# Linear attention's inside-chunk scores: 16 full-array products replaced by 64 row-tile products in one block

## The chip, the cores and the metric

The kernel runs on the 8 cores of one Trainium2 chip. Each core computes one batch element of 512 tokens by 128 features, with no exchange between cores. The metric is device time of the slowest core, in microseconds.

## The reference, cut to what matters

The layer is `x + LinearAttention(LN(x)) + MoEAttention(LN(x))`. The second branch (routed q, k and v projections, causal softmax attention, expert output projection) surrounds the change in every engine's order but isn't edited. The edited part is the linear attention, with 16 heads of 8 features:

```python
q = elu(xn @ Wq + bq) + 1.0 ; k = elu(xn @ Wk + bk) + 1.0 ; v = xn @ Wv + bv
# for each token i, per head:
s = s + outer(k_i, v_i) ; z = z + k_i
value_i = (q_i @ s) / (q_i . z + 1e-6)
out = values @ Wo + bo
```

The kernel does this by chunks of 32 tokens: scores `k . q` inside a chunk, masked to the past, are multiplied by v; what earlier chunks contribute comes from summed states.

## The kernel before, in words

512 tokens are 4 tiles of 128 (i), each of 4 chunks of 32 (j), so NC = 16 chunks (c). `q_t` and `k_t` hold the activated queries and keys, features on the 128 partitions, tokens along the row. The 16 heads are 4 head groups (n) of 4 places (s): rows 32n to 32n+31 are the features of group n.

`k_places` (L846 on VectorE, L520 on ScalarE) holds for each chunk four copies of the keys, each masked to the 8 rows of one place. `q_groups` (L852 on VectorE, L527 on ScalarE, after a zeroing at L682) holds for each chunk the queries spread block-diagonally: the rows of group n are put only into the columns of group n, all else is zero. So one matmul per chunk (L1211) with `k_places` as 128x128 weights and `q_groups` as the 128x128 moving operand gives the scores of all 16 heads of the chunk. Tile i's four chunks fill PSUM bank `score_ps[i]`, in the order c_ps, d_ps, b_ps, a_ps. VectorE multiplies a bank by the causal pattern into `scores` (mask_scores, L872). Then `chunk_states(i)` (L1117 to L1119 with 32, 64 and 96 rows) may write state sums into the same bank, and `mask_prefix(i)` (L880) reads them out. The same banks then serve the softmax branch: `k_transpose` (L1312), `q_transpose` (L1305), `soft_scores` (L1325, L1327), whose operands VectorE finishes in `q_low` (L919) and `k_low_part` (L924).

Interleaved with all of this run the 32 expert blocks `y(i, p)` (L1117 to L1119, 384 columns), which rotate over three banks and are read by VectorE (`y_add`, L895 and L899) or ScalarE (`y_scale`, L573), with sums on GpSimd (L396, L402). `y_finish` (L915) puts the two partial sums of a tile together for `qkv`. `sim_spread` (L1151) is a small early matmul with a 16-row, 128-column f32 weight. `la_within` (L1276) multiplies the masked scores by `v_blocks` in column tiles of 32. `keep_weights` (L554) starts the DMA chain that ends in `rw_spread`, which `mix` (L945) reads.

Every engine's order is written out by hand in the kernel; engines meet only at semaphores. TensorE's order around the change is

```python
y(2, 1) ; linear_scores(0) ; linear_scores(1) ; y(2, 2)
chunk_states(0) ; chunk_states(1) ; y(2, 3) ; y(2, 4)
linear_scores(2) ; k_transpose(0) ; y(2, 5) ; y(2, 6) ; q_transpose(0)
y(2, 7) ; chunk_states(2) ; linear_scores(3) ; q_transpose(1)
y(3, 0) ; soft_scores(0) ; y(3, 1) ; k_transpose(1) ; chunk_states(3)
```

VectorE runs `y_add(0,6)`, `group_q(2)`, `y_add(1,0)`, ... `y_add(1,6)`, `group_q(3)`, `place_k(3)`, `y_add(2,0)`, `y_sum_v(1)`, `mask_scores(0)`, `mask_scores(1)`, `y_add(2,2)`, `mask_prefix(0)`, `mask_prefix(1)`, `y_finish(0)`, `y_add(2,4)`, `mask_scores(2)`, and so on.

Of the kernel before, what the change touches and what calls it, by code (L numbers as in the profile page):

```python
# [9 lines left out]
ALU = mybir.AluOpType  # L10
ACT = mybir.ActivationFunctionType
AX = mybir.AxisListType

P = 128
# [8 lines left out]
def build(nc, x_in, gate_in, lin_in, w3_in, out_in, out):  # L23
# [4 lines left out]
    C = 32  # L28
    CT = P // C
    NC = T // C  # L30
    H, M = 16, 8
    G = 4
# [20 lines left out]
    with ctx:  # L53
        def sb(name, shape, dt=F32):
            return ctx.enter_context(nc.sbuf_tensor(name, shape, dt))

        def sem(name):
            return ctx.enter_context(nc.semaphore(name))
# [8 lines left out]
        sim, gates, bqk, ident, past, place_mask = (gate_pack[:, a:b] for a, b in zip(cuts, cuts[1:]))  # L67
# [58 lines left out]
        q_t = sb("q_t", [P, T])  # L126
        k_t = sb("k_t", [P, T])
        k_places = sb("k_places", [P, NC, S4, C])
        q_groups = sb("q_groups", [P, NC, G, C])
        k_tok_hi = sb("k_tok_hi", [P, NT, D], F16)  # L130
# [5 lines left out]
        scores = sb("scores", [P, NT, CT, G, C])  # L136
# [42 lines left out]
        score_ps = (c_ps, d_ps, b_ps, a_ps)  # L179
# [68 lines left out]
        elu_parts = sem("elu_parts")  # L248
        q_ready = sem("q_ready")
# [3 lines left out]
        v_spread = sem("v_spread")  # L253
        groups_v = sem("groups_v")
        groups_s = sem("groups_s")
        places_v = sem("places_v")
# [45 lines left out]
        def tile(t, i):  # L302
            return t[:, i * P:(i + 1) * P]
# [174 lines left out]
        def _(act):  # L478
# [43 lines left out]

            def group_q(n):

                act.wait_ge(q_ready, 1)
                rows = slice(C * n, C * n + C)
                a_.activation(q_groups[rows, :, n, :], q_t[rows, :].rearrange("p (c t) -> p c t", t=C),  # L527
                              ACT.Copy).then_inc(groups_s, 1)

            def spread_v(s, j):  # L530
# [98 lines left out]
            place_k(0)  # L629
            y_scale(1, 3)  # L630
            group_q(0)
            group_q(1)
            y_scale(1, 5)
# [46 lines left out]
        def _(dve):  # L680
            v = nc.vector
            v.memset(q_groups[:, :, :, :], 0.0)  # L682
            v.memset(logits[:, :, E:E + 1], 0.0)
# [164 lines left out]

            def group_q(n):
                dve.wait_ge(q_ready, 1)  # L850
                rows = slice(C * n, C * n + C)
                v.tensor_copy(q_groups[rows, :, n, :], q_t[rows, :].rearrange("p (c t) -> p c t", t=C))\  # L852
                 .then_inc(groups_v, 1)

            def values():
# [13 lines left out]
            def mask_scores(n):  # L869

                dve.wait_ge(score_ready, n + 1)
                v.tensor_tensor(scores[:, n, :, :, :].rearrange("p j g t -> p (j g) t"),  # L872
                                score_ps[n][:, :].rearrange("p (c t) -> p c t", t=C),
                                past.unsqueeze(1).broadcast_to([P, CT * G, C]), ALU.mult).then_inc(score_masked, 1)

# [163 lines left out]
            y_add(0, 6)  # L1039
            group_q(2)  # L1040
            y_add(1, 0)
# [6 lines left out]
            y_add(1, 6)  # L1048
            group_q(3)
            place_k(3)  # L1050
# [60 lines left out]
        def _(pe):  # L1111
# [87 lines left out]

            def linear_scores(i):  # L1200

                if i == 0:
                    pe.wait_ge(places_v, 2)
                    pe.wait_ge(places_s, 2)
                    pe.wait_ge(groups_v, 2)
                    pe.wait_ge(groups_s, 2)

                pe.wait_ge((elu_parts, elu_parts, k_tok_lo_ready, v_ready)[i], (2, 4, 1, 1)[i])
                for j in range(CT):
                    c = i * CT + j  # L1210
                    last = t_.matmul(tile(score_ps[i], j), k_places[:, c, :, :].rearrange("p s t -> p (s t)"),  # L1211
                                     q_groups[:, c, :, :].rearrange("p g t -> p (g t)"), start=True, stop=True)
                last.then_inc(score_ready, 1)
# [53 lines left out]
            def la_within(i):  # L1267

                o = la_place(i)
                if i == 0:  # L1270
                    pe.wait_ge(v_spread, S4 // 2 * CT)
                    pe.wait_ge(v_moved, 16 * S4 // 2 * CT)
                for n in range(G):
                    for j in range(CT):
                        c = i * CT + j
                        last = t_.matmul(o[C * j:C * j + C, n * S4 * M1:(n + 1) * S4 * M1],  # L1276
                                         scores[:, i, j, n, :], v_blocks[:, i, j, :, n, :],
                                         start=(i == 0 and j == 0 and n == 0), stop=(n == G - 1),
                                         skip_group_check=True)
                if i % 2 == 1:  # L1280
                    last.then_inc(la_ready, 1)
# [126 lines left out]
            y(2, 1)  # L1408
            linear_scores(0)
            linear_scores(1)  # L1410
            y(2, 2)
# [3 lines left out]
            y(2, 4)  # L1415
            linear_scores(2)
            k_transpose(0)
# [4 lines left out]
            chunk_states(2)  # L1422
            linear_scores(3)
            q_transpose(1)
# [98 lines left out]
```

## Time and profile before

| | us |
|---|---|
| median of 3 runs (lowest to highest) | 66.43 (66.38 to 67.31) |
| the profiled execution, device time | 66.36 |
| its span on the slowest core (core 5) | 64.2 |
| spans of the other cores | 61.3 to 64.2 |
| TensorE matmul busy | 56.5 (88%) |
| VectorE busy | 49.6 (77%) |
| ScalarE busy | 37.8 (59%) |
| GpSimd busy | 42.5 (66%) |

The span is the time from the first to the last instruction of the slowest core; 2.2 us of the device time lie around it. Busy times are sums over the whole span, and the share differs much from stage to stage. In the first 17 us the program loads, normalises and routes; from there to about 46 us it runs the expert blocks with the linear attention's preparation between them; from there to the end come the linear attention's results, the softmax attention and the output.

### The profile page before, as it was taken

The page shows a single profiled execution, that of the slowest core. Times are in us where ns is not written, and L with a number is a line of the kernel's source. Part 1 is how long each engine was busy: PE and PEld are TensorE (multiplying, and loading weights), DVE is VectorE, ACT ScalarE, POOL GpSimd, SP SyncE. Part 2 cuts the span into 40 slices and gives each one's busy share as a digit, 9 for nine tenths or more (in the row PEclk, how much of TensorE's full clock was granted, in tenths as well). Part 3 has the DMA queues.
Part 4 walks back from the last instruction along what each step waited for, and adds up shares of the span by engine and source line. Part 5 has one row for each costly group of instructions (what it writes and reads, how often), then busy time and mean ns, then how long its engine had stood idle before and what let it go on. Part 6 is the DMA issues. An engine that isn't in the chain of part 4 may idle for free.

```text
span 64.2 us, 1602 instructions; the slowest of 8 cores (61.3 to 64.2 us)
## 1 busy us (share of the span) xinstructions
PE 56.5 (88%) x591; PEld 40.7 (63%) x591; DVE 49.6 (77%) x147; ACT 37.8 (59%) x93; POOL 42.5 (66%) x47
## 2 busy tenths in 40 slices
PE   4955994799999697994999999999999999999950
PEld 4944773343844153661956858666688689999930
DVE  2949762597449999999888999999989987808920
ACT  2510128875479958999980384888856395760000
POOL 6927952999707999879969968405489849094000
PEclk9999755555599999999999999999999999999999
DMA  0957999930001210000003989998200000000031
GB/s 0 216 27 262 286 297 336 336 111 9 0 0 25 33 29 6 0 0 0 5 20 68 152 184 227 222 224 185 55 10 0 0 10 0 0 0 0 5 119 44
DMA packets 4375, 5.62 MB, mean 88 GB/s; under 512 B 1408, under 2 KB 2560, under 8 KB 4368
## 3 DMA queue, kind: packets, MB, share of 16 engines
q1 hardware_dynamic: 4224, 5.43, 34.9%
q10 hardware_dynamic: 144, 0.10, 0.6%
q8 instruction: 4, 0.07, 0.4%
q14 instruction: 3, 0.02, 0.1%
HBM read 5.09 MB, written 0.29 MB: 84 GB/s over the span
## 4 chain that ended last, share of the span: by engine, by line
PE 61%; DVE 16%; DMA 12%; issue 3%; SPq 2%; ACT 2%
DMA stage<-w_in 12%; PE out_ps L1356 6%; PE g_ps L1211 6%; PE y_ps L1117 6%; PE g_ps L1117 5%; PE y_ps L1119 5%; PE y_ps L1118 5%; DVE acc_v L899 4%; PE g_ps L1342 4%; PE g_ps L1118 3%; PE g_ps L1119 3%; PE g_ps L1366 3%; DVE q_groups L852 3%; PE g_ps L1276 2%; DVE k_t L841 2%
## 5 line engine op out<-in xcount | busy, mean ns | idle before, releaser
L396 POOL TENSOR_TENSOR acc_s<-acc_s,y_tmp 128x384 f32<-128x384 f32 x13 | 13.5, 1037 | 7.9 <-ACT y_tmp L573 7.4
L573 ACT ACTIVATE y_tmp<-y_ps,rw 128x192 f32<-128x192 f32 x26 | 9.5, 430 | 3.5 <-PE y_ps L1119 3.4
L1117 PE MATMUL y_ps<-w_hi,xt_hi 128*128 128x384 f16 x32 | 10.9, 340 | 0.4 <-DVE acc_v L895 0.4
L1118 PE MATMUL y_ps<-w_lo,xt_hi 128*128 128x384 f16 x32 | 10.7, 333 | 0.0
L1119 PE MATMUL y_ps<-w_hi,xt_lo 128*128 128x384 f16 x32 | 10.6, 332 | 0.0
L421 POOL TENSOR_TENSOR mixed_lo<-mixed,mixed_hi 128x512 f16<-128x512 f32 x6 | 6.9, 1158 | 2.9 <-ACT mixed_hi L595 2.9
L899 DVE SCALAR_TENSOR_TENSOR acc_v<-y_ps,rw,acc_v 128x192 f32<-128x192 f32 x22 | 8.0, 407 | 0.9 <-PE y_ps L1119 0.9
L1129 PE MATMUL y_ps<-warm_bf 128*32 128x128 bf16 x64 | 7.1, 289 | 0.9 <-POOL warm_bf L352 0.9
L386 POOL TENSOR_TENSOR w_lo<-stage,w_hi 128x768 f16<-128x768 f32 x4 | 6.4, 1640 | 1.6 <-ACT w_hi L495 1.6
L1129 PEld LDWEIGHTS y_ps<-warm_bf 128*32 128x32 bf16 x64 | 5.9, 134 | 2.3 <-issue 1.2
L945 DVE TENSOR_TENSOR mixed<-rw_spread,g_ps 128x512 f32<-128x512 f32 (+1 forms) x10 | 5.4, 574 | 0.8 <-PE g_ps L1342 0.5
L1117 PEld LDWEIGHTS y_ps<-w_hi,xt_hi 128*128 128x128 f16 x32 | 3.2, 99 | 3.6 <-ACT y_tmp L573 1.1
L1211 PE MATMUL g_ps<-q_groups,k_places 128*128 128x128 f32 x32 | 4.2, 280 | 0.8 <-DVE k_places L846 0.8
L1211 PEld LDWEIGHTS g_ps<-q_groups,k_places 128*128 128x128 f32 x32 | 3.9, 192 | 1.3 <-DVE k_places L846 1.2
L1119 PEld LDWEIGHTS y_ps<-w_hi,xt_lo 128*128 128x128 f16 x32 | 3.2, 100 | 2.3 <-issue 0.3
L495 ACT ACTIVATE w_hi<-stage 128x768 f16<-128x768 f32 x4 | 3.4, 840 | 2.1 <-DMA stage<-w_in 1.9
L1356 PE MATMUL out_ps<-eo_hi,mixed_hi 128*128 128x128 f16 x24 | 4.2, 220 | 0.0
L1356 PE MATMUL out_ps<-eo_hi,mixed_lo 128*128 128x128 f16 x24 | 4.2, 219 | 0.0
L1356 PE MATMUL out_ps<-eo_lo,mixed_hi 128*128 128x128 f16 x24 | 4.2, 219 | 0.0
L573 ACT ACTIVATE acc_s<-y_ps,rw 128x192 f32<-128x192 f32 x8 | 2.9, 416 | 1.5 <-PE y_ps L1119 1.4
L1118 PEld LDWEIGHTS y_ps<-w_lo,xt_hi 128*128 128x128 f16 x32 | 3.2, 100 | 0.9
L595 ACT ACTIVATE mixed_hi<-mixed 128x512 f16<-128x512 f32 x6 | 3.5, 626 | 0.2 <-DVE mixed L945 0.2
(183 smaller groups left out, 151.5 us busy)
## 6 DMA issues: line engine op xcount, KB each, us to landing
rw_spread<-rw_rows SPq DMA_DIRECT2D x4, 512.0 KB, 9.6
stage<-w_in SPq DMA_DIRECT2D x4, 384.0 KB, 8.4
out_pack<-out_pack_in SPq DMA_DIRECT2D x1, 776.0 KB, 11.0
x<-x_in SPq DMA_DIRECT2D x2, 128.0 KB, 3.3
lin_pack<-lin_pack_in SPq DMA_DIRECT2D x1, 256.0 KB, 6.0
out<-out_sb SPq DMA_DIRECT2D x1, 192.0 KB, 2.1
v_blocks<-v_ones SPq DMA_DIRECT2D x8, 18.0 KB, 1.9
gate_pack<-gate_pack_in ACTq DMA_DIRECT2D x1, 99.0 KB, 3.2
```

Of the source, the lines that this page charges most:

```text
L386: g.tensor_tensor(w3_lo[:, part, :], stage[:, part, :], w3_hi[:, part, :], ALU.subtract)\
L396: g.tensor_tensor(acc_s[:, i, :, :], acc_s[:, i, :, :], y_tmp[:, count % TMP, :, :], ALU.add)\
L421: g.tensor_tensor(mixed_lo[:, i, pairs, :], mixed[:, i, pairs, :], mixed_hi[:, i, pairs, :], ALU.subtract).then_inc(mixed_lo_ready, 1)
L573: a_.activation(dst, bank[:, u * W3:(u + 1) * W3], ACT.Copy, scale=rw[:, i, 2 * p + u:2 * p + u + 1]).then_inc(y_read["S"], 1)
L899: v.scalar_tensor_tensor(out=acc_v[:, i, u, :], in0=y, scalar=weight_of, in1=acc_v[:, i, u, :], op0=ALU.mult, op1=ALU.add)\
L945: v.tensor_tensor(mixed[:, i, pairs, :], rw_spread[:, pairs, i * P:(i + 1) * P], attn_ps[:, 0:P].unsqueeze(1).broadcast_to([P, n, P]), ALU ...
L1117: t_.matmul(dst, lh, rh, start=True, stop=False)
L1118: t_.matmul(dst, lh, rl, start=False, stop=False)
L1119: last = t_.matmul(dst, ll, rh, start=False, stop=True)
L1129: t_.matmul(y_ps[0][0:C, 0:P], warm_bf[:, :], warm_bf[:, 0:1].broadcast_to([P, P]), start=True, stop=True)
L1211: last = t_.matmul(tile(score_ps[i], j), k_places[:, c, :, :].rearrange("p s t -> p (s t)"), q_groups[:, c, :, :].rearrange("p g t -> p (g ...
L1356: last = t_.matmul(out_place(i), lhs[:, i, p, :], rhs[:, p, :], start=(i == 0 and p == 0 and lhs is mixed_hi and rhs is eo_hi), stop=False ...
```

## The change

The block-diagonal `q_groups` is dropped, with its zeroing, its four copies and its two semaphores. The scores are computed straight from `q_t`: for each chunk and each head group one matmul contracts only that group's 32 rows, with a 32x128 slice of `k_places` as weights and 32 columns of `q_t` moving. Group n has a bank of its own, which collects its 16 chunks, so four neighbouring matmuls use four different row tiles of the array and four different banks. All 64 matmuls run in one block, at the place of the first two of the four calls; the calls for tiles 2 and 3 are gone from their later places. `mask_scores(n)` now reads the bank of group n over all chunks, its output is strided, and all four wait for the end of the whole block.

```diff
-            v.memset(q_groups[:, :, :, :], 0.0)
...
-            def group_q(n):
-                dve.wait_ge(q_ready, 1)
-                rows = slice(C * n, C * n + C)
-                v.tensor_copy(q_groups[rows, :, n, :], q_t[rows, :].rearrange("p (c t) -> p c t", t=C))\
-                 .then_inc(groups_v, 1)
...
-                dve.wait_ge(score_ready, n + 1)
-                v.tensor_tensor(scores[:, n, :, :, :].rearrange("p j g t -> p (j g) t"),
+                dve.wait_ge(score_ready, 1)
+                v.tensor_tensor(scores[:, :, :, n, :].rearrange("p i j t -> p (i j) t"),
                                 score_ps[n][:, :].rearrange("p (c t) -> p c t", t=C),
-                                past.unsqueeze(1).broadcast_to([P, CT * G, C]), ALU.mult).then_inc(score_masked, 1)
+                                past.unsqueeze(1).broadcast_to([P, NC, C]), ALU.mult).then_inc(score_masked, 1)
...
-            def linear_scores(i):
-                if i == 0:
-                    pe.wait_ge(places_v, 2)
-                    pe.wait_ge(places_s, 2)
-                    pe.wait_ge(groups_v, 2)
-                    pe.wait_ge(groups_s, 2)
-                pe.wait_ge((elu_parts, elu_parts, k_tok_lo_ready, v_ready)[i], (2, 4, 1, 1)[i])
-                for j in range(CT):
-                    c = i * CT + j
-                    last = t_.matmul(tile(score_ps[i], j), k_places[:, c, :, :].rearrange("p s t -> p (s t)"),
-                                     q_groups[:, c, :, :].rearrange("p g t -> p (g t)"), start=True, stop=True)
+            def linear_scores():
+                pe.wait_ge(places_v, 2)
+                pe.wait_ge(places_s, 2)
+                pe.wait_ge(q_ready, 1)
+                pe.wait_ge(v_ready, 1)
+                pe.wait_ge(k_tok_lo_ready, 1)
+                for c in range(NC):
+                    for n in range(G):
+                        group = slice(C * n, C * n + C)
+                        last = t_.matmul(score_ps[n][:, c * C:(c + 1) * C],
+                                         k_places[group, c, :, :].rearrange("p s t -> p (s t)"),
+                                         q_t[group, c * C:(c + 1) * C], start=True, stop=True)
                 last.then_inc(score_ready, 1)
...
                 if i == 0:
+                    pe.wait_ge(score_masked, G)
                     pe.wait_ge(v_spread, S4 // 2 * CT)
...
-            linear_scores(0)
-            linear_scores(1)
+            linear_scores()
...
-            linear_scores(2)
             k_transpose(0)
...
             chunk_states(2)
-            linear_scores(3)
             q_transpose(1)
```

VectorE's order loses `group_q(2)` and `group_q(3)`, ScalarE's loses `group_q(0)` and `group_q(1)`. All else keeps its place.

## Rows read from the trace of the kernel before

**Rows 1.** The cores: span, mean granted TensorE clock.

```profile
core 0: 61.3 us, clock 1.000
...
core 5: 64.2 us, clock 0.920
```

**Rows 2.** Core 5 by stretches: length, busy (instructions) of PE, PEld, DVE, ACT, POOL, clock.

```profile
7.30:17.50 10.20, 9.04 (x59) 5.64 (x59) 5.88 (x36) 6.31 (x11) 8.09 (x6) 0.50 0.60 190
...
33.20:46.40 13.20, 13.20 (x107) 9.01 (x106) 12.56 (x33) 8.56 (x29) 7.83 (x8) 1.00 0.78 160
46.40:61.90 15.50, 15.44 (x292) 13.93 (x290) 11.65 (x30) 7.58 (x18) 9.03 (x9) 1.00 0.01 3
```

**Rows 3.** Who TensorE waited for: total, times, longest (us).

```profile
PE g_ps L1211 <- DVE k_places L846: 0.8, 1, 0.8
...
PE y_ps L1117 <- DVE acc_v L895: 0.4, 1, 0.4
```

**Rows 4.** The chain that ended last, 22 to 30.5 us: start, us, what.

```profile
23.13 0.73 DVE q_groups L852
...
28.70 0.91 DVE q_groups L852
...
29.64 0.71 DVE k_places L846
```

**Rows 5.** The score matmuls, line L1211, and their blocks in TensorE's order of time.

```profile
L1211 PEld LDWEIGHTS g_ps<-q_groups,k_places x32: 186/192/193, 30.4 to 39.7; 128*128 128x128 f32 x32
L1211 PE MATMUL g_ps<-q_groups,k_places x32: 273/275/377, 30.4 to 39.8; 128*128 128x128 f32 x32
...
30.39 2.05 PE L1211 MATMUL g_ps<-q_groups,k_places 128*128 128x128 f32 x16 [0.83 <-DVE k_places L846]
...
35.49 1.05 PE L1211 MATMUL g_ps<-q_groups,k_places 128*128 128x128 f32 x8
...
38.94 1.10 PE L1211 MATMUL g_ps<-q_groups,k_places 128*128 128x128 f32 x8
```

**Rows 6.** The 16-row, 128-column f32 weight at 16 moving columns, L1151.

```profile
L1151 PE MATMUL y_ps<-sim_diag,ones x2: 369/380/391, 7.3 to 7.5; 16*128 16x16 f32 x2
...
7.27 0.60 PE L1151 MATMUL y_ps<-sim_diag,ones 16*128 16x16 f32 x2
```

**Rows 7.** Column tiles of 32, L1276, and one stretch of them on TensorE.

```profile
L1276 PEld LDWEIGHTS g_ps<-v_blocks,scores x128: 106/109/113, 46.4 to 51.4; 128*32 128x32 f32 x128
...
46.68 0.46 PE L1276 MATMUL g_ps<-v_blocks,scores 128*32 128x36 f32 x28
```

**Rows 8.** TensorE where the contraction goes from 32 rows to 64.

```profile
32.94 0.22 PE L1118 MATMUL g_ps<-v_lo,k_tok_hi 32*128 32x144 f16 x1
33.00 0.22 PE L1119 MATMUL g_ps<-v_hi,k_tok_lo 32*128 32x144 f16 x1
33.16 0.23 PE L1117 MATMUL g_ps<-v_hi,k_tok_hi 64*128 64x144 f16 x1
```

**Rows 9.** VectorE in order of time.

```profile
30.26 0.73 DVE L895 TENSOR_SCALAR acc_v<-y_ps,rw 128x192 f32<-128x192 f32 x2
...
31.59 0.69 DVE L872 TENSOR_TENSOR scores<-g_ps,gate_pack 128x512 f32<-128x512 f32 x1 [0.18 <-PE g_ps L1211]
32.48 0.69 DVE L872 TENSOR_TENSOR scores<-g_ps,gate_pack 128x512 f32<-128x512 f32 x1 [0.20 <-PE g_ps L1211]
...
35.24 0.85 DVE L915 TENSOR_TENSOR qkv<-sum_v,sum_s 128x384 f32<-128x384 f32 x1
...
43.24 0.29 DVE L924 SCALAR_TENSOR_TENSOR k_low<-g_ps,k_high 128x128 f16<-128x128 f32 x1
...
47.27 0.69 DVE L945 TENSOR_TENSOR mixed<-rw_spread,g_ps 128x512 f32<-128x512 f32 x1 [0.22 <-DMA rw_spread<-rw_rows]
```

**Rows 10.** ScalarE in order of time.

```profile
26.01 1.27 ACT L527 ACTIVATE q_groups<-q_t 32x512 f32<-32x512 f32 x2
...
27.93 0.72 ACT L520 ACTIVATE k_places<-k_t,gate_pack 128x512 f32<-128x512 f32 x1
```

**Rows 11.** TensorE in order of time, at three calls of the softmax branch.

```profile
36.38 0.27 PE L1312 MATMUL g_ps<-gate_pack,qkv 128*128 128x128 f32 x1
...
40.48 0.22 PE L1325 MATMUL g_ps<-k_high,q_halves 128*128 128x128 f16 x1
...
43.59 0.28 PE L1325 MATMUL g_ps<-k_high,q_halves 128*128 128x256 f16 x1
```

More of the change, by code:

```diff
@@ L128, in build @@
         k_places = sb("k_places", [P, NC, S4, C])
-        q_groups = sb("q_groups", [P, NC, G, C])
         k_tok_hi = sb("k_tok_hi", [P, NT, D], F16)
@@ L253, in build @@
         v_spread = sem("v_spread")
-        groups_v = sem("groups_v")
-        groups_s = sem("groups_s")
         places_v = sem("places_v")
@@ L521, in place_k @@
                               scale=place_mask[:, s:s + 1]).then_inc(places_s, 1)
-            def group_q(n):
-                act.wait_ge(q_ready, 1)
-                rows = slice(C * n, C * n + C)
-                a_.activation(q_groups[rows, :, n, :], q_t[rows, :].rearrange("p (c t) -> p c t", t=C),
-                              ACT.Copy).then_inc(groups_s, 1)
             def spread_v(s, j):
@@ L630, in _ @@
             y_scale(1, 3)
-            group_q(0)
-            group_q(1)
             y_scale(1, 5)
@@ L847, in place_k @@
                                 place_mask[:, s:s + 1], None, ALU.mult).then_inc(places_v, 1)
-            def group_q(n):
-                dve.wait_ge(q_ready, 1)
-                rows = slice(C * n, C * n + C)
-                v.tensor_copy(q_groups[rows, :, n, :], q_t[rows, :].rearrange("p (c t) -> p c t", t=C))\
-                 .then_inc(groups_v, 1)
             def values():
@@ L1039, in _ @@
             y_add(0, 6)
-            group_q(2)
             y_add(1, 0)
@@ L1048, in _ @@
             y_add(1, 6)
-            group_q(3)
             place_k(3)
```

## Prediction

> **What bounds the kernel now.** I read the table of cores first, then busy time by stretches, TensorE's waits, the chain, and last the orders of time of TensorE, VectorE and ScalarE on the slowest core. The cores: core 5 ends 2.9 us after core 0 and has the lower mean clock [rows 1]. That comes from one stretch of 10.2 us at half the clock (1.2 instead of 2.4 GHz) [rows 2], long before the change; I leave it as it is and work on core 5. Between 33.2 and 46.4 us TensorE is busy for 13.20 of 13.20 us, VectorE for 12.56 [rows 2]: two engines are full at once, which is the fact that decides this change. Before that, TensorE has two waits for VectorE, 0.4 us at an expert block and 0.8 us at the first score matmul [rows 3], and the chain from 23 to 30.4 us lies on VectorE and passes through both of its `q_groups` copies and the last `k_places` [rows 4]. From 30.39 us on the chain is TensorE's without an idle piece worth naming, to the last output.
>
> **Part 1, copies removed.** VectorE loses two copies, 0.73 and 0.91 us, both on the chain [rows 4]. ScalarE loses 1.27 us just ahead of its last `k_places` at 27.93 [rows 10], so that one comes about 1 us earlier, limited by the expert blocks before it, and ends near 27.7. VectorE's `place_k(3)` is then last: it ended at 30.35 and ends at about 30.35 - 1.64 = 28.7. TensorE's work before it fits, since its 0.4 and 0.8 us of waiting go [rows 3]. So the score block starts at 28.75 instead of 30.39: 1.64 us earlier. The zeroing at L682 runs before x has arrived and counts as nothing; if that cover were gone it would be another gain.
>
> **Part 2, what the block costs on TensorE.** Before, each matmul is two records. 16 records span 2.05 us with 0.275 for the last, so one comes every (2.05 - 0.275)/15 = 0.118 us, and the four calls take 32 x 0.118 = 3.8 us of issue [rows 5]. After, there are 128 records, each with a 32x128 weight load and 32 moving columns. No row shows row tiles side by side, so I bound it.
> - What one tile needs: the two records of L1151 have 16 rows, 128 weight columns and 16 moving columns. The second starts 0.60 - 0.37 = 0.23 us after the first [rows 6], at half the clock [rows 2], so 0.118 us at full clock. That is the 0.118 of the full 128x128 matmul [rows 5]: the 128 weight columns set it, and fewer rows or fewer moving columns bring nothing.
> - What tiles do side by side: in the column tiles of L1276, 28 records span 0.46 us with 0.196 for the last, so one comes every 0.264/27 = 0.0098 us, while one such load alone lasts 0.109 [rows 7]. Loads and matmuls of different tiles overlap there fully.
> - Lower bound: row tiles as fast as these column tiles, 128 x 0.0098 = 1.3 us. Upper bound: no overlap at all, 128 x 0.118 = 15.1 us.
> - My value: overlap of four as in the column tiles, load time as in L1151, so 32 records per row tile at 0.112 to 0.118, 3.6 us, plus 0.1 for the change to 32 rows: between 33.00 and 33.16 a step from 32 to 64 rows takes 0.16 where its neighbours take 0.06 [rows 8]. Together 3.7 us.
>
> The Trainium skill, TensorE: Matmul & The Clock Gate, section LDWEIGHTS (loading the stationary operand), says that a 32x128 load takes as long as a 128x128 one, about its columns over 1.2 GHz; this speaks against any gain from shorter contractions. By it the estimate is 32 x 107 ns = 3.4 us. The trace agrees: 0.118 us for 16 rows as for 128 [rows 5, 6].
>
> So TensorE's sum is unchanged: 3.7 us in one piece in place of 3.8 in three. The block ends at 28.75 + 3.7 = 32.45.
>
> **Part 3, where it moves VectorE.** `mask_scores(0)` used to start at 31.59, 0.26 us after the issue of the first eight records was over (30.39 + 0.94), while the next eight still ran [rows 5, 9]. Now it waits for all 128. The last matmul being short, it starts at about 32.65, 1.06 us later than before. VectorE's work between, started at 30.26 before and 28.62 now, takes 1.2 us either way, so VectorE stands idle for almost 3 us where it stood for 0.2. It regains 0.28, as the second mask follows at once (0.61 after the first, not 0.89 [rows 9]), and about 0.1 in a gap further on. Net: VectorE is 0.68 us later than before from `mask_prefix(1)` on. Its remaining work is the same (four masks of 0.69; I take the strided output at no cost, as `place_k` writes such a pattern too; if not, at most 0.1 each), and with 0.64 us of idle time in 13.2 [rows 2] it can't catch up by more than that.
>
> **Part 4, TensorE behind it.** Queued behind the score block are y(2,2), 0.49 us, and `chunk_states(0)`, which now can't start before the first mask is done, at 33.4: a new wait of 0.5 us. `k_transpose(0)` needs `y_finish(0)`, which ran at 35.24 [rows 9] and will run at 35.9 to 36.7; the 0.9 us of scores that stood ahead of it are gone, so TensorE waits there for some 0.65 and issues at 36.8 instead of 36.38 [rows 11]. `soft_scores(0)` needs `k_low_part(0)`, 0.68 later: TensorE waits about 0.65 and issues at 40.8 instead of 40.48 [rows 11]. `soft_scores(1)` was released by `k_low_part(1)` already before: 43.24 + 0.29 = 43.53, issued at 43.59 [rows 9, 11]; it moves to 44.27, a wait of 0.33. Sum of new waits 0.5 + 0.65 + 0.65 + 0.33 = 2.13 us, against 1.64 us of earlier start: TensorE ends up 0.5 us later. From there its order has no slack to the end. The DMA behind `rw_spread` starts about 1 us earlier with ScalarE, and the 0.22 us that VectorE waited for it [rows 9] goes, but TensorE isn't waiting there. Sum: 66.36 + 0.5 = 66.9 us. The median shown, 66.43, is the profiled time within 0.1, so nothing is added.
>
> Its own range: 66.2 if VectorE catches up its 0.64, 67.7 if a row tile needs 0.14 us per record (load and matmul of one tile not overlapped: 0.118 + 0.027) instead of 0.115. A measurement here can tell about 2%, 1.3 us.
>
> **Rivals.**
> - *Fast row tiles.* If the loads in row tiles go as in L1276, the block is 1.3 us, ends at 30.05, and the first mask starts at 30.25, 1.34 us earlier than before; with 0.38 regained, VectorE and TensorE both run 1.7 us ahead: 64.6 us. For it: the tiles of L1276 [rows 7]. Against: their weights have 32 columns, these have 128, and L1151 shows the price of 128 [rows 6].
> - *Two at a time.* The two records of one matmul use the same row tile, one after the other. If TensorE takes instructions in order, the second holds up the next tile, and only one load per pair overlaps: 64 x 0.11 = 7.0 us, 3.3 more than in the forecast, all of it idle for VectorE: 70.2 us. Against: the same pattern of pairs in L1276 runs at 0.0098 [rows 7].
> - *One at a time (the other side, for certain).* If row tiles share the load path, 128 x 0.118 = 15.1 us, 11.4 more: 78.3 us. It decides as soon as a record costs over 0.04 us in the mean, where the block takes 5 us and the time passes 67.8. For it: no row shows two row tiles at once, and the steps between different row counts cost 0.1 us each [rows 8].
> - *The clock.* Half of the clock was granted for 10.2 us once, after a thinner stretch [rows 2]. Short matmuls with long loads could bring such a stretch at 32 us, where TensorE is full: 10.2 us do 5.1 us of work: 66.9 + 5 = 72. Lower bound 2.9, what core 5 lost to core 0 [rows 1]. Against: the stretch with the column tiles ran at full clock [rows 2].
>
> The same page of the Trainium skill, Part 3: Packing small matmuls, has four row tiles of K=32 and 512 columns 3.07 times faster than one after another. By it the estimate would be 15.1/3.07 = 4.9 us, 1.2 over my block, and the time 68.1; no row here shows it, and it lies between my forecast and the second rival.
>
> **How the numbers follow.** Forecast 0.58, fast row tiles 0.13, two at a time 0.11, one at a time 0.08, clock 0.10. The forecast is the likeliest: 66.9. The range takes in forecast, fast tiles and two at a time, together 0.82: 64.5 to 70.3. Faster by over 2% (under 65.1): 0.13. Slower by over 2% (over 67.8): 0.11 + 0.08 + 0.10 and 0.03 from the forecast's upper edge, 0.32. Within 2%: 0.55.
>
> **What would show it.** The score block starts near 28.75 with no wait or a small one (part 1). Its 128 records span about 3.7 us, with starts in one row tile some 0.115 apart (part 2); 1.3, 7 or 15 us tell the rivals. VectorE shows one idle time of nearly 3 us, released by the score matmul (part 3). TensorE shows waits of 0.3 to 0.7 us at `chunk_states(0)`, `k_transpose(0)`, `soft_scores(0)` and `soft_scores(1)`, released by VectorE (part 4). I am wrong if the block's length is off by over 1 us, if TensorE doesn't wait for VectorE after it, or if the half-clock stretch of another core moves.

## The result, and the profile after the change

| | before | after |
|---|---|---|
| median of 6 runs each (lowest to highest), us | 67.05 (66.38 to 67.67) | 68.71 (68.10 to 68.98) |
| ratio, with its 95% interval | | 1.035 (1.029 to 1.042) |
| profiled execution: device time, span, us | 66.36, 64.2 | 68.10, 66.3 |

The kernel became 3.5% slower. That lies inside the range forecast, and outside what the forecast called its likeliest case. Some executions of every kernel are a few per cent longer than its others, with a lower clock on some cores: medians are of all executions, except those headed "undisturbed", which leave the longer ones out.

The table of cores of the kernel after, three of its rows:

```profile
core 0: 66.1 us, clock 0.897
core 1: 66.3 us, clock 0.923
...
core 3: 64.7 us, clock 0.972
```

Before, five of the eight cores had a mean clock of 1.000; now none has. Where it went, the page of the slowest core (core 1) says at once, in its 40 slices of busy tenths and granted clock:

```profile
DVE  0079466949999999920865488999999988808920
PEclk9999999999999999995555559999999999999999
```

Six slices of 1.66 us each in the middle are at half the clock, and over the same slices VectorE has digits of 0 to 8 where the kernel before kept it full [rows 2]. Core 1 by stretches (columns as in rows 2):

```profile
27.00:29.60 2.60, 2.60 (x93) 2.60 (x96) 1.56 (x3) 2.50 (x8) 2.38 (x4) 1.00 0.04 10
29.60:39.80 10.20, 10.20 (x80) 6.25 (x77) 5.50 (x12) 2.58 (x6) 4.33 (x5) 0.50 0.77 167
39.80:66.00 26.20, 23.61 (x352) 18.67 (x350) 20.34 (x52) 14.49 (x41) 12.79 (x13) 1.00 0.11 28
```

TensorE is busy for 10.20 of 10.20 us at 0.50, that is at 1.2 GHz, and so does 5.1 us of work in them; VectorE is busy for 5.50 where it had 12.56 of 13.20 [rows 2]. The score block itself, on core 1 (whose clock falls inside it) and on core 3 (whose clock is full until 33.9):

```profile
L1189 PE MATMUL g_ps<-q_t,k_places x128: 271/271/398, 27.0 to 31.3; 32*128 32x32 f32 x128
```

```profile
L1189 PE MATMUL g_ps<-q_t,k_places x128: 271/271/292, 28.0 to 31.5; 32*128 32x32 f32 x128
```

On core 3 the 128 records span 3.77 us from the first start to the end of the last: that is the forecast's 3.7. VectorE on core 1, from the activations to behind the block:

```profile
18.47 1.49 DVE L828 SCALAR_TENSOR_TENSOR k_t<-elu_e,elu_r 128x512 f32<-128x512 f32 x1
19.88 0.73 DVE L880 SCALAR_TENSOR_TENSOR acc_v<-y_ps,rw,acc_v 128x192 f32<-128x192 f32 x2
20.54 0.73 DVE L876 TENSOR_SCALAR acc_v<-y_ps,rw 128x192 f32<-128x192 f32 x2
21.19 1.35 DVE L887 TENSOR_TENSOR sum_v<-acc_v 128x192 f32<-128x192 f32 x1
...
25.92 1.02 DVE L833 TENSOR_SCALAR k_places<-k_t,gate_pack 128x512 f32<-128x512 f32 x1
...
27.52 1.04 DVE L887 TENSOR_TENSOR sum_v<-acc_v 128x192 f32<-128x192 f32 x1
31.79 1.29 DVE L853 TENSOR_TENSOR scores<-g_ps,gate_pack 128x512 f32<-128x512 f32 x2 [3.23 <-PE g_ps L1189]
...
34.26 0.61 DVE L861 TENSOR_TENSOR prefix<-g_ps,out_pack 128x432 f32<-128x432 f32 x1 [0.53 <-PE g_ps L1098]
35.67 0.61 DVE L861 TENSOR_TENSOR prefix<-g_ps,out_pack 128x432 f32<-128x432 f32 x1 [0.81 <-PE g_ps L1098]
...
37.59 0.74 DVE L880 SCALAR_TENSOR_TENSOR acc_v<-y_ps,rw,acc_v 128x192 f32<-128x192 f32 x2 [0.85 <-PE y_ps L1098]
```

The idle time before the first mask is the one that was forecast at almost 3 us. It is 3.23 us here, where the clock fell inside the block, and 2.28 on each of the seven other cores. What stands behind it was not forecast: VectorE waits again and again for TensorE, which runs at half the clock. Three rows of this list are also longer than before: `sum_v` at 1.35 (0.65 before on core 5), the last `k_places` at 1.02 where it was 0.71 [rows 4], and the second `sum_v` at 1.04 (0.50 before). GpSimd on core 1 at those times:

```profile
21.06 1.26 POOL L424 TENSOR_TENSOR res<-x,out_pack 128x512 f32<-128x512 f32 x1
...
25.66 1.00 POOL L393 TENSOR_TENSOR acc_s<-acc_s,y_tmp 128x384 f32<-128x384 f32 x1
...
27.35 2.13 POOL L393 TENSOR_TENSOR acc_s<-acc_s,y_tmp 128x384 f32<-128x384 f32 x2
```

**Two lengths to compare kernels by.** The early half-clock stretch that core 5 had before [rows 2] comes to other cores in other executions and moves everything behind it. So from here on I split a span at the first score matmul. The *run-up* goes from the start of the key activation (VectorE, `k_t`) to that matmul, the *stage* from that matmul to the end of the span. Before, the run-up is 9.43 us on all eight cores (within 0.01) and the stage 33.85 on all eight (core 5: 64.2 less 30.39 [rows 5]). After:

| core | block starts | stage, us | half clock behind the block, us |
|---|---|---|---|
| 0 | 28.2 | 37.8 | 32.3 to 39.2 |
| 1 | 27.0 | 39.3 | 29.6 to 39.8 |
| 2 | 27.3 | 38.0 | 32.5 to 39.3 |
| 3 | 28.0 | 36.7 | 33.9 to 37.3 |
| 4 | 28.2 | 37.7 | 32.2 to 39.1 |
| 5 | 27.8 | 37.7 | 31.6 to 38.4 |
| 6 | 27.3 | 37.8 | 32.8 to 36.2 |
| 7 | 27.4 | 37.7 | 31.5 to 38.4 |

The run-up is 8.52 on all eight: 0.91 us gained. The stage is 2.9 to 5.4 us longer. Every core has a stretch at half clock that starts between 2.6 and 5.9 us after the block's first matmul. Before, none had one behind its score matmuls. Core 1 gains 0.91 and loses 5.4, but its block starts 3.4 us earlier than core 5's did before, as core 1 had no early stretch in this execution; so the slowest core's span grew by 2.1 us only.

Cores 3 and 6 have a stretch of the same length, 3.4 us, and stages 1.07 us apart. Core 6 has one more delay, which is not the clock's: its third `sum_v` takes 1.19 us, where core 3's takes 0.36, and TensorE waits 1.19 us for the `k_low` behind it, where core 3's waits 0.35.

```profile
39.05 1.19 DVE L887 TENSOR_TENSOR sum_v<-acc_v 128x192 f32<-128x192 f32 x1
```

```profile
41.14 0.23 PE L1305 MATMUL g_ps<-k_high,q_halves 128*128 128x128 f16 x1 [1.19 <-DVE k_low L905]
```

### The profile page after: what moved, and what is told of

Its sections match the earlier page's. It is cut to its first block, busy times and chain, and to the rows that moved or that the text cites. A ratio compares the mean times of both kernels' runs of the same rounds, so it can differ in the third digit from the quotient of the medians.

```text
span 66.3 us, 1789 instructions; the slowest of 8 cores (64.7 to 66.3 us)
## 1 busy us (share of the span) xinstructions
PE 58.0 (88%) x687; PEld 41.4 (62%) x687; DVE 47.2 (71%) x144; ACT 36.6 (55%) x91; POOL 41.9 (63%) x47
## 4 chain that ended last, share of the span: by engine, by line
PE 50%; DVE 19%; DMA 14%; issue 6%; SPq 4%; ACT 3%; DVEq 0%
DMA stage<-w_in 14%; PE g_ps L1189 7%; PE out_ps L1336 6%; PE y_ps L1096 4%; DVE acc_v L880 4%; PE g_ps L1322 4%; PE y_ps L1098 4%; PE y_ps L1097 4%; DVE acc_v L876 3%; PE g_ps L1096 3%; PE g_ps L1346 3%; PE g_ps L1256 2%; DVE k_t L828 2%; DVE k_places L833 2%; SPq L317 2%
## 5 line engine op out<-in xcount | busy, mean ns | idle before, releaser
L1096 PE MATMUL y_ps<-w_hi,xt_hi 128*128 128x384 f16 x32 | 11.6, 362 | 1.3 <-DVE acc_v L876 1.3
L1098 PE MATMUL y_ps<-w_hi,xt_lo 128*128 128x384 f16 x32 | 11.4, 357 | 0.0
L1097 PE MATMUL y_ps<-w_lo,xt_hi 128*128 128x384 f16 x32 | 11.4, 357 | 0.0
L1108 PE MATMUL y_ps<-warm_bf 128*32 128x128 bf16 x64 | 6.6, 276 | 0.9 <-POOL warm_bf L349 0.9
L853 DVE TENSOR_TENSOR scores<-g_ps,gate_pack 128x512 f32<-128x512 f32 x4 | 2.7, 684 | 3.2 <-PE g_ps L1189 3.2
L1189 PEld LDWEIGHTS g_ps<-q_t,k_places 32*128 32x128 f32 x128 | 4.6, 227 | 0.5 <-DVE k_places L833 0.5
L1189 PE MATMUL g_ps<-q_t,k_places 32*128 32x32 f32 x128 | 4.7, 308 | 0.1
```

The lines of the kernel that those rows point to most:

```text
L1096: t_.matmul(dst, lh, rh, start=True, stop=False)
L1097: t_.matmul(dst, lh, rl, start=False, stop=False)
L1098: last = t_.matmul(dst, ll, rh, start=False, stop=True)
L1108: t_.matmul(y_ps[0][0:C, 0:P], warm_bf[:, :], warm_bf[:, 0:1].broadcast_to([P, P]), start=True, stop=True)
L1189: last = t_.matmul(score_ps[n][:, c * C:(c + 1) * C], k_places[group, c, :, :].rearrange("p s t -> p (s t)"), q_t[group, c * C:(c + 1) * C ...
```

## The experiments

My theory: the thin weight-load-bound stream of the block (32 moving columns against 128 weight columns) makes the granted clock fall. Rivals: the dependencies (one block, four late masks) do it by starving engines; or the dropped copies do, by moving the block in time; or the block's uninterrupted length.

**wide: 128 moving columns.** Every score matmul streams a whole tile of queries, which gives other numbers in the banks; dependencies and instruction count are unchanged.

```diff
-t_.matmul(score_ps[n][:, c*C:(c+1)*C], k_places[group, c]..., q_t[group, c*C:(c+1)*C])
+t_.matmul(tile(score_ps[n], c % CT),   k_places[group, c]..., tile(q_t, c // CT)[group, :])
```

> The changed kernel, but each of the 64 row-tile matmuls streams 128 query columns of its tile instead of 32 (same weights, same order, same waits; the scores come out wrong, as each chunk's columns are written over later ones). A load of 128 columns takes as long as the stream of 128, so the block should stay at about 3.6 us. Theory CLOCK (the thin streams of the block make the clock fall behind it, and that costs about 2 us): no half-clock stretch between 29 and 42 us, first score matmul to end about 36.0 us on every core, time 66.0 to 67.2 us. Rival STRUCTURE (the late masks and VectorE's idle time cost it all, TensorE at half clock only fills waits): the time stays at 68.3 to 69.0 whether the clock falls or not. Rival LOADS (the streams share a path with the loads): the block grows to 7 us or more, time over 71.

**oneblock: one block of full-array products.** The kernel before, with its copies, and all four calls at the first call's place.

```diff
-linear_scores(0); linear_scores(1)
+linear_scores(0); linear_scores(1); linear_scores(2); linear_scores(3)
 ...
-dve.wait_ge(score_ready, n + 1)
+dve.wait_ge(score_ready, NT)
```

> The kernel before (block-diagonal queries, their copies, full-array products), with all four calls in one block at the place of the first two, and all masks waiting for the last. It has the late masks of the change, but neither the row tiles nor the copies' removal. My forecast's part 3 and 4 say: the block lasts 3.8 us, masks start 2.6 us later than before, and the stage from first score matmul to end grows from 33.85 to about 36.0, time 68.5 to 69.2. Theory CLOCK: no half-clock stretch behind the block, as its streams are full. Rival: if the clock falls here too, the block's length and VectorE's waits, not the row tiles, drop it, and the time is over 70.

**copies: the kernel after, with the four copies.** They stand in their old places and TensorE waits for them, though nothing reads them; the zeroing is left out.

```diff
+group_q(2)      # VectorE; and group_q(3), and 0 and 1 on ScalarE
 ...
+pe.wait_ge(groups_v, 2); pe.wait_ge(groups_s, 2)
```

> The changed kernel with the four query copies kept in their places on VectorE and ScalarE and waited for, but read by nobody (the zeroing is left out). Forecast's part 1: VectorE's two copies lie on the chain, so the first score matmul starts 1.64 us later than in the changed kernel and the time is 70.0 to 70.6. Rival SHARED (VectorE's other work runs slower or waits anyway, so only part of the copies' time was gained): the start moves by 0.5 to 1.0 us and the time is 69.0 to 69.8. Rival: no move, 68.7.

**half: the block in two halves** with an expert block, 0.5 us of dense work, between them.

```diff
-linear_scores(); y(2, 2)
+linear_scores(0, 2); y(2, 2); linear_scores(1, 2)
```

> The changed kernel with its block cut in two halves of 32 matmuls, with the expert block y(2,2) between them instead of behind them; everything else waits for the second half. Theory CLOCK: the halves are 1.8 us each with 0.5 us of full streams between, so the clock falls on fewer cores or not at all; where it doesn't, first score matmul to end is about 36.0, time 66.8 to 67.8. STRUCTURE: masks start 0.6 us later than in the changed kernel, TensorE has no work to cover the first mask, time 68.9 to 69.4.

These four ran on one chip beside the kernel before, 65.47 us there (undisturbed 65.31):

| kernel | median, us | undisturbed | ratio (95%) | run-up | stage | half clock behind the block |
|---|---|---|---|---|---|---|
| wide | 65.49 | 65.38 | 1.005 (0.999 to 1.010) | 8.52 | 35.56 to 35.87 | no core |
| oneblock | 67.08 | 66.89 | 1.027 (1.015 to 1.038) | 9.43 | 35.53 to 35.69 | no core |
| copies | 69.66 | 69.66 | 1.069 (1.063 to 1.075) | 9.43 | 37.74 to 39.23 | all 8 |
| half | 69.09 | 69.09 | 1.063 (1.052 to 1.074) | 8.52 | 38.2 to 39.9 | all 8 |

The score matmuls of wide on core 6, and its core 6 by stretches around them:

```profile
L1189 PE MATMUL g_ps<-q_t,k_places x128: 270/270/372, 26.3 to 29.9; 32*128 32x128 f32 x128
```

```profile
26.00:30.00 4.00, 3.91 (x130) 3.66 (x128) 1.88 (x4) 3.90 (x10) 3.25 (x4) 1.00 0.05 12
30.00:40.00 10.00, 9.22 (x78) 5.08 (x71) 9.42 (x23) 4.79 (x16) 6.16 (x6) 1.00 0.88 192
```

Four times the columns take the same 3.6 us (first start to last), the clock stays at 1.00, and the time is 0.5% over the kernel before instead of 3.5%. Oneblock keeps the clock too, with full-array products; its block and TensorE's waits on core 0:

```profile
L1211 PE MATMUL g_ps<-q_groups,k_places x32: 275/275/377, 27.9 to 31.5; 128*128 128x128 f32 x32
```

```profile
PE g_ps L1325 <- DVE k_low L924: 0.3, 1, 0.3
PE g_ps L1117 <- DVE scores L872: 0.3, 1, 0.3
PE g_ps L1312 <- DVE qkv L915: 0.2, 1, 0.2
```

Its stage is 1.7 us longer than the kernel before, with no clock in it: that is what putting the block in one piece costs here, with full-array products as with row tiles (wide: 35.56 less 33.85, also 1.7). In half, core 2 still falls, though the two halves are 0.5 us apart:

```profile
25.79 1.99 PE L1189 MATMUL g_ps<-q_t,k_places 32*128 32x32 f32 x64
27.71 0.34 PE L1096 MATMUL y_ps<-w_hi,xt_hi 128*128 128x384 f16 x1
...
28.30 1.99 PE L1189 MATMUL g_ps<-q_t,k_places 32*128 32x32 f32 x64
```

```profile
25.80:30.60 4.80, 4.49 (x131) 3.95 (x131) 1.80 (x4) 3.62 (x9) 3.94 (x5) 1.00 0.05 12
30.60:37.40 6.80, 6.30 (x30) 3.48 (x31) 4.82 (x11) 1.00 (x3) 2.56 (x3) 0.50 1.01 230
```

Half has a wait of 0.8 us at `chunk_states(0)` that the kernel after lacks, but on six of its eight cores the clock fell before that wait. So neither the dependencies (oneblock) nor the missing copies (copies) nor a halved block (half) decides on the clock; the moving columns do (wide).

**again, trail, trail64, trailq.** The kernel after unaltered; the same with each product streaming its own chunk and what follows it up to 128 or 64 columns, where later chunks overwrite the surplus, so that the kernel computes what it did; and trail with the block cut into four, spread, and the three finishing steps of VectorE ahead of the masks.

```diff
+cols = slice(c * C, min(c * C + 128, T))        # trail; 64 in trail64
-t_.matmul(score_ps[n][:, c*C:(c+1)*C], k_places[group, c]..., q_t[group, c*C:(c+1)*C])
+t_.matmul(score_ps[n][:, cols], k_places[group, c]..., q_t[group, cols])
# trailq, TensorE:
+linear_scores(0,4); y(2,2); linear_scores(1,4); y(2,3); linear_scores(2,4); y(2,4)
+linear_scores(3,4); chunk_states(0); chunk_states(1)
# trailq, VectorE: y_add(2,2), y_finish(0), y_add(2,4) ahead of mask_scores(0..2)
```

> The changed kernel unaltered, beside the kernel before and the three below on one chip, since the kernel before ran 1.6 us apart on the two chips so far. CLOCK: half clock behind the block on all cores, stage from first score matmul to end 36.7 to 39.3 us, time 3 to 6% over before.

> The changed kernel with each row-tile matmul streaming 128 query columns from its own chunk on (fewer at the end); the columns beyond its own 32 land where the next chunks write after it, so the scores are the reference's. CLOCK: block 3.6 us, no half clock behind it, stage first score matmul to end 35.6 us as measured with 128 columns of the tile, time within 1% of the kernel before, 2 to 5% below the changed kernel. Rival: the earlier result came from wrong numbers in the scores (different values, different power); then the clock falls here and the time is that of the changed kernel.

> As the kernel with trailing columns, but 64 columns instead of 128. The dose between 32 and 128: if the clock goes by how full the streams are, half clock shows on some cores or in shorter stretches; time between before + 0.5% and the changed kernel's. If 64 is enough, it equals the 128-column kernel; if not at all, it equals the changed kernel.

> Trailing columns of 128, and the block cut in four quarters of 16 matmuls with y(2,2), y(2,3) and y(2,4) between them instead of behind; on VectorE y_add(2,2), y_finish(0) and y_add(2,4) go ahead of the masks. VectorE has 2 us of work inside the block where it stood idle for 3. If the late masks cost the stage its 1.7 us (35.6 against 33.85), then it falls to 34.2 to 35.0 and the time to 0.5 to 1.5% below the kernel before. Rival: later masks hold up chunk_states and the softmax branch's transposes by more than the refilled idle time, stage 35.6 or more, time at or above the kernel before.

| kernel | median, us (before: 66.39) | undisturbed (before: 65.46) | run-up | stage | half clock behind the block |
|---|---|---|---|---|---|
| again | 68.88 | 68.83 | 8.52 | 36.8 to 38.1 | all 8 |
| trail | 66.46 | 66.05 | 8.52 | 35.49 to 35.97 | no core |
| trail64 | 66.47 | 66.32 | 8.52 | 35.50 to 35.83 | no core |
| trailq | 72.72 | 69.87 (one of 6) | 8.52 | 37.5 to 40.9 | 6 of 8, later |

One expression gives back 2.4 us (2.8 by the undisturbed medians), and with 64 columns no core lost the clock either. Trail64's block on core 1, then trail's core 0 by stretches behind its own, with TensorE's rows there at which it waited (idle time and releaser in brackets):

```profile
L1190 PE MATMUL g_ps<-q_t,k_places x128: 243/270/318, 27.2 to 30.7; 32*128 32x64 f32 x120, 32*128 32x32 f32 x8
```

```profile
31.00:35.00 4.00, 3.59 (x30) 1.89 (x29) 3.85 (x9) 0.73 (x2) 2.64 (x3) 1.00 0.73 178
35.00:39.00 4.00, 3.63 (x28) 2.04 (x27) 3.91 (x10) 3.04 (x10) 3.15 (x4) 1.00 1.10 213
```

```profile
31.68 0.23 PE L1096 MATMUL g_ps<-v_hi,k_tok_hi 32*128 32x144 f16 x1 [0.22 <-DVE scores L853]
31.75 0.22 PE L1097 MATMUL g_ps<-v_lo,k_tok_hi 32*128 32x144 f16 x1
...
34.66 0.33 PE L1293 MATMUL g_ps<-gate_pack,qkv 128*128 128x128 f32 x1 [0.19 <-DVE qkv L896]
...
38.59 0.23 PE L1306 MATMUL g_ps<-k_high,q_halves 128*128 128x128 f16 x1 [0.35 <-DVE k_low L905]
```

At full clock VectorE is full again (3.85 and 3.91 of 4.00) and TensorE waits for it, as the forecast said. Trailq is a miss: I took it that TensorE would be kept fed by spreading the quarters. Core 1:

```profile
34.40:36.50 2.10, 1.28 (x19) 0.71 (x15) 1.91 (x4) 0.00 (x0) 1.11 (x2) 1.00 1.20 173
36.50:43.00 6.50, 5.71 (x28) 2.92 (x27) 2.96 (x7) 2.23 (x7) 1.30 (x2) 0.50 0.88 180
```

It idles for 0.8 of 2.1 us, as the late masks hold up `chunk_states`, and the clock falls behind that, with the same moving columns as in trail. I take the waits as the cause, but no run varies them alone, and cores 0 and 5 have the same waits (two of 0.8 us each) and don't fall at all behind the scores. Those two still have stages of 38.7 and 37.5: the order alone costs 2.0 us or more against trail's 35.5.

**resid, fin, early, both**, all built on trail: whether the time that part 1 and part 4 lost can be had back.

```diff
# resid, GpSimd: residual() moved from behind v_low to behind y_sum_s(2)
# fin, VectorE: y_finish(0) moved ahead of mask_scores(0)
# early: fin, and TensorE:
-linear_scores(); y(2, 2); chunk_states(0); chunk_states(1); y(2, 3)
+y(2, 2); linear_scores(); y(2, 3); chunk_states(0); chunk_states(1)
#        and VectorE y_add(2, 2) ahead of y_finish(0), ScalarE y_scale(1, 7) right behind place_k(1)
# both: early and resid
```

> The kernel with 128 trailing columns, but GpSimd's residual sum is taken out from beside VectorE's y_sum_v(0) and put after y_sum_s(2). SHARED (in the changed kernel y_sum_v(0) came to lie beside it and took 1.35 us instead of 0.65, which ate most of the 0.73 us that the copies' removal should have brought beyond the measured 0.91): y_sum_v(0) takes about 0.65, the score block starts 0.5 to 0.7 us earlier after the key activation (8.52 to about 7.9 us), time about 0.5 us less than with trailing columns alone. Rival: GpSimd's next sum moves up into the same place and slows the same instruction; start stays at 8.5 us.

> 128 trailing columns, and VectorE's y_finish(0) moved from behind mask_prefix(1) to ahead of mask_scores(0), into VectorE's idle time under the block. If VectorE's lateness is what stretches the stage, its work after the block is 0.5 us less and the stage from first score matmul to end falls from 35.5 to about 35.0; time 0.3 to 0.6 us less. Rival: TensorE's wait for the first mask and the states behind it sets the pace, stage stays 35.5.

> As the one with y_finish(0) moved, and besides y(2,2) goes ahead of the score block with its VectorE sum ahead of the masks, y(2,3) covers the first mask, and ScalarE reads y(1,7) before it spreads v. VectorE's idle time under the block is filled with 1.2 us of work. Expected: block starts 0.3 to 0.5 us later, stage 34.2 to 34.6 us, sum 43.1 or less against 43.3 of the kernel before; clock full. Rival: with y(2,2) gone from behind the block, later blocks leave TensorE short of work behind it and the clock falls, time over 67.

> The last two together: order of the early version and the residual sum moved. If both effects stand and are independent, the time is 0.3 to 1.0 us below the kernel before. Rival: each only removes a wait that the other also covers, time equal to the early version.

| kernel | median, us (before: 66.35) | undisturbed (before: 65.49) | ratio (95%) | run-up | stage at full clock, by core |
|---|---|---|---|---|---|
| resid | 66.17 | 66.02 | 0.999 (0.992 to 1.007) | 8.25 | 35.5 to 36.4 |
| fin | 69.29 | 66.50 (one of 4) | none | 8.52 | 36.3 to 36.5 on six, 39.1 and 39.2 with half clock |
| early | 66.36 | 65.84 | 0.987 (0.965 to 1.010) | 8.84 | 35.0 to 36.6 |
| both | 65.83 | 65.79 | 0.985 (0.968 to 1.003) | 8.57 | 35.0 to 36.4 |

Run-up and stage together are 43.28 us before. With each kernel's shortest stage they are 44.0 (trail), 43.75 (resid), 44.8 (fin), 43.9 (early) and 43.6 (both), and with its longest up to 1.5 us more. None beats the kernel before by this sum. The three intervals of the times all hold 1, and both's undisturbed median of 65.79 lies over the 65.49 of the kernel before, so its ratio of 0.985 is no sign of a gain.

What sets the longer stages apart can be read from VectorE's rows. Core 5 of both, stage 36.4:

```profile
47.24 0.69 DVE L926 TENSOR_TENSOR mixed<-rw_spread,g_ps 128x512 f32<-128x512 f32 x1 [1.68 <-DMA rw_spread<-rw_rows]
```

Core 4 of both has no such wait at this row and a stage of 35.0. In trail, trail64, resid, early and both, every core whose stage is 0.3 us or more over the shortest of its kernel waits there, for 0.65 to 1.86 us; cores that wait less than 0.6 us there lose 0.25 at most. In early and both eight of 16 cores wait over 1 us there, in trail, trail64 and resid one of 24: a faster stage reaches this row more often before the DMA chain behind `keep_weights` has landed.

Fin is a miss with a lesson. Its VectorE on core 3, and GpSimd beside it:

```profile
37.60 1.19 DVE L887 TENSOR_TENSOR sum_v<-acc_v 128x192 f32<-128x192 f32 x1
```

```profile
35.11 3.47 POOL L393 TENSOR_TENSOR acc_s<-acc_s,y_tmp 128x384 f32<-128x384 f32 x3 [1.34 <-ACT y_tmp L563]
```

The same `sum_v` took 0.36 us on core 0 of trail, where GpSimd had just ended an add. In fin GpSimd's third add is running when it starts. It ends at 38.79, 0.21 us after GpSimd's end at 38.58, and `k_low` is late by what it lost: on this core TensorE waits 1.2 us for it, where trail's waits 0.4. All eight cores of fin have this wait of 1.2 us; two of them lose the clock within it or at its end, from 38.8 and 39.8 on, and six don't.

**The pattern in all of them.** On core 0 of resid GpSimd's add and not its residual stands beside the first `sum_v`:

```profile
21.80 2.14 POOL L393 TENSOR_TENSOR acc_s<-acc_s,y_tmp 128x384 f32<-128x384 f32 x2
```

```profile
21.93 1.09 DVE L887 TENSOR_TENSOR sum_v<-acc_v 128x192 f32<-128x192 f32 x1
```

And with the copies back, on core 2 of copies, the copy is long and `sum_v` is short:

```profile
20.31 0.73 DVE L851 COPY q_groups<-q_t 32x512 f32<-32x512 f32 x1
...
21.73 0.65 DVE L905 TENSOR_TENSOR sum_v<-acc_v 128x192 f32<-128x192 f32 x1
```

In each of these VectorE's operation ends a fixed time after the GpSimd operation that was already running when it started. Over all cores of the fourteen profiled executions, that time goes by the operation and not by its duration:

| VectorE's operation | pairs | ends behind GpSimd's end by, us | its duration, us | with no GpSimd operation running |
|---|---|---|---|---|
| `sum_v` | 377 | 0.21 to 0.23 in 352, up to 0.35 | 0.35 to 1.37 | 0.36 |
| `k_places` | 112 | 0.28 to 0.29 | 0.70 to 1.02 | 0.47 |
| `q_groups` copy | 48 | 0.28 to 0.29 | 0.73 to 0.91 | not seen |
| `qkv` (`y_finish`) | 208 | 0.41 to 0.53 | 0.55 to 1.25 | 0.55 |
| `q_t`, `k_t` | 224 | 0.55 | 0.90 to 1.49 | not seen |

It waits for GpSimd's end; it isn't slowed in proportion. The operations here that read PSUM are not held up: `y_add` took 0.40 to 0.42 us in each of 3360 cases, whatever GpSimd did, and the masks 0.67 to 0.69. Nor is every operation from SBUF to SBUF: `den`, a reciprocal with one input, took 0.33 to 0.35 us in all 224 cases, 216 of them beside GpSimd. The Trainium skill, SBUF — State Buffer, section "SBUF: two separate sides", describes this: VectorE and GpSimd share a pair of ports by an exclusive lock, and whichever starts first has it for its whole instruction. VectorE needs it in its two-port modes, or with two inputs from SBUF while GpSimd reads SBUF. The runs agree, with their fixed 0.22 to 0.55 us behind the end.

## Why the prediction was right or wrong, step by step

**What bounds the kernel** held: with VectorE and TensorE both full, each step that made VectorE late came out as a TensorE wait.

**Part 1 (copies removed, 1.64 us) was mis-sized: measured 0.91.** I took the two copies' durations as what their removal gives. Without the first, `sum_v` starts 0.88 us earlier relative to the key activation (2.72 after it, not 3.60), but it grows from 0.66 to 1.35, since it now starts 0.13 after GpSimd's residual and not 1.01. Without the second, the last `k_places` starts another 1.06 earlier and grows from 0.70 to 1.02, beside GpSimd's add. 0.88 - 0.70 + 1.06 - 0.31 = 0.93. Both copies had themselves been waiting for GpSimd: their 0.73 and 0.91 [rows 4] held some of that wait, and it passed to what came next. Copies makes the run-up 9.43 again, as before, with `sum_v` at 0.65; resid, with the residual out of the way, gains 0.27 more and not the full 0.7, as the next add stands there.

**Part 2 (the block, 3.7 us) was right:** 3.77 from the first start to the last end. At full clock the four tiles of a round start 0.007 us apart and each round 0.112 after the one before, 32 x 0.112 = 3.6 us. The rivals "fast row tiles" (1.3 us), "two at a time" (7.0) and "one at a time" (15.1) are out. (The mark set for the last doesn't fit its own sum: records of 0.04 us make a block of 5.1 us, 1.4 over the forecast's, and so 68.3 us, not 67.8.) From the factor 3.07 at 512 columns in the Trainium skill, TensorE: Matmul & The Clock Gate, Part 3: Packing small matmuls, the estimate was 4.9 us. Here, at 32 to 128 columns, the block is 3.6 where the forecast's sum for one tile after another was 15.1, a factor of 4.2, and the measurement decides. The same page's section LDWEIGHTS (loading the stationary operand) gives 107 ns for 128 columns; the trace is near it, with a round every 0.112 us at 32 rows and 32 or 64 moving columns, and 0.112 to 0.115 at 128.

**Part 3 (VectorE idle for almost 3 us)** was right in kind and too large for these kernels: 2.28 on seven cores after and on all of trail. The forecast took 1.2 us for VectorE's work ahead of the masks, as before. It takes 1.7, since the second `sum_v` now starts while a GpSimd add is running and takes 1.04 us, not 0.50. The start of the masks isn't moved by that. Oneblock, where this `sum_v` stays at 0.50, has the forecast's value, 2.85.

**Part 4 (four TensorE waits, 2.13 us)** was right in kind and a little large. Without the clock, the stage grew by 35.5 - 33.85 = 1.65 us (trail, trail64, resid), 1.7 in wide and oneblock. The brackets of trail's rows sum to 0.8 only, because they count from the recorded end of the matmul before, and a record of an expert block lasts 0.33 us while the next starts 0.16 to 0.17 after it. So I compare starts, from the first score matmul (30.39 before, 27.09 on core 0 of trail), and add to those of before what scores now stand ahead: 1.83 us for the two later calls (their starts to the next matmul, 0.89 and 0.94), 0.94 for the last alone.

| | before, core 5 | with the scores | trail, core 0 | late in all | forecast of the wait | measured |
|---|---|---|---|---|---|---|
| `chunk_states(0)`, second record [rows 8] | 2.55 | 4.38 | 4.66 | 0.28 | 0.5 | 0.28 |
| `k_transpose(0)` [rows 11] | 5.99 | 6.93 | 7.57 | 0.64 | 0.65 | 0.36 |
| `soft_scores(0)` [rows 11] | 10.09 | 10.09 | 11.50 | 1.41 | 0.65 | 0.77 |
| `soft_scores(1)` [rows 11] | 13.20 | 13.20 | 14.86 | 1.66 | 0.33 | 0.25 |

The 0.77 holds 0.2 that arose at the two transposes ahead of it. From there to the end nothing is added: 1.66. All four places are right. From the block's start the forecast had them at 4.65, 8.05, 12.05 and 15.52 (33.4, 36.8, 40.8 and 44.27 less 28.75), measured are 4.59, 7.57, 11.50 and 14.86: VectorE caught up about 0.5 us between the first and the second, inside the 0.64 that I kept as the lower edge and didn't take. One small term was wrong: VectorE's wait for the DMA of `rw_spread`, 0.22 us before, was to go; without a lost clock it grew on some cores, to 0.79 in trail.

**The net of parts 1 to 4** was forecast at +0.5 us; at full clock it is -0.91 + 1.65 = +0.74. Wide's ratio is 0.5% over the kernel before, and the undisturbed medians of trail and trail64 are 0.9% and 1.3% over (66.05 and 66.32 against 65.46). This is the forecast's likeliest case, and it is what the kernel would have been with 64 or 128 moving columns.

**The clock is the step that failed.** The forecast's sum took it as full. The rival "the clock" had 0.10, and it is what happened, on all eight cores of after and of again. That the measured time still lies in the range is luck: the range reached up to 70.3 for "two at a time", which did not happen, and the clock rival's own 72 lay outside it. My reason against it was that the stretch with the column tiles ran at full clock [rows 2]. That row was misread. The column tiles stream 36 columns every 0.0098 us [rows 7]; the row tiles stream 32 every 0.028 (3.6/128) and a record with 128 columns needs no longer (wide), so most of the time between is the weight load's. Both are shown as busy for the whole stretch, so a busy share could not tell them apart. Wide, trail and trail64 differ from after in moving columns alone, and lose no clock. The rival's own price was too high: 5 us for 10.2 at half clock, with a lower bound of 2.9. Measured against a stage of 35.5: 3.8 for 10.2 us (core 1), 2.2 to 2.5 for 6.8 (cores 0, 2, 4, 5, 7), 1.2 for 3.4 (core 3); core 6's 2.3 for 3.4 hold the other delay shown above. Core 1's stretch costs 3.8 and not the 5.1 us that half of it would be. TensorE is busy through all of it (10.20 of 10.20), over places where trail waits, so I take it that some of part 4's 1.66 us is filled by the slower work and isn't paid twice.

**Open.** Why the stretch lasts 3.4 us on one core, 6.8 on another and 10.2 on a third, and starts up to 3 us apart; whether 32 moving columns would also lose the clock without row tiles, as no run has thin full-array products; and what makes the clock fall on six cores of trailq and two of fin and not on the others, which have the same waits.

## What to carry to other kernels

Don't count a matmul's moving columns as saved when its weight load sets its pace: here 32 columns cost the same 0.112 us as 128 and lost the clock behind them, so stream more columns and let later products overwrite them. A removed VectorE operation gives only what the next one doesn't lose; look in the order of time whether GpSimd is running at the new start, and take GpSimd's end plus the operation's own share (0.22 to 0.55 us here) as the end. Where two engines are full at once, gathering one's work into a block makes the other idle for the block's length, and most of that comes back as waits.

## What the runs showed of the hardware

- 128 f32 records of 32x128 weights in four row tiles take 3.5 to 3.6 us from the first start to the last with 32, 64 or 128 moving columns. Behind the version with 32 the granted clock went from 2.4 to 1.2 GHz on 32 of 32 profiled cores (after, again, copies, half), 2.1 to 5.9 us after its first matmul. Behind those with 64 or 128 in one block, and behind full-array products, it did so on none of 56 (wide, trail, trail64, oneblock, resid, early, both); fin, with 128 columns, lost it on 2 of 8, in a wait 12 us after its first matmul.
- A busy share of 2.60 of 2.60 us, as core 1 has just ahead of its fall, doesn't speak for a full clock.
- A clock lost at 36.5 us in trailq followed a stretch with TensorE busy for 1.28 of 2.10 us, with the moving columns of trail in its score products; two cores with the same waits kept it.
- `sum_v`, `k_places`, the `q_groups` copies, `qkv`, `q_t` and `k_t` on VectorE, all f32 from SBUF to SBUF, ended a fixed time of their own (0.21 to 0.55 us) after a GpSimd operation that was running at their start: `sum_v` took 0.36 us with GpSimd just done, 1.35 behind its residual. `y_add`, which reads PSUM, took 0.40 to 0.42 us throughout.
